# Graph network in two layers: the low copy a chunk later, the x product and the row keys earlier

**Trace summary.** How to read it: one execution, slowest core, us unless ns; L and a number is a source line. 1 busy time by engine, 2 the same in 40 slices (tenths; PEclk the granted TensorE clock), 3 DMA queues, 4 the chain that set the end, 5 groups by cost and what they waited for, 6 DMA issues and landing times.

```text
span 925.6 us, 21030 instructions
## 1 busy us (share of the span) xinstructions
PE 848.0 (92%) x8962; PEld 756.9 (82%) x8962; DVE 772.8 (83%) x1043; ACT 502.0 (54%) x924; POOL 98.0 (11%) x77
## 2 busy tenths in 40 slices
PE   2263999999999999999999999799999999999996
PEld 2252888899888898888898888688889889888985
DVE  6997999999999999999999972477666766766885
ACT  1579588888888888888888873111110111111011
POOL 6880203003030030000000000000000000000000
PEclk9855999999999999999999999899999999999999
DMA  4541434346443464433454300776677667667750
GB/s 108 118 158 54 165 146 172 150 195 246 157 171 152 161 236 194 163 146 151 178 215 180 148 13 13 203 288 225 238 288 262 231 257 291 235 236 289 261 207 18
DMA packets 38596, 169.42 MB, mean 183 GB/s; under 512 B 8140, under 2 KB 21651, under 8 KB 35552
## 3 DMA queue, kind: packets, MB, share of 16 engines
q1 hardware_dynamic: 32188, 160.25, 45.8%
q0 software_dynamic: 6000, 6.48, 2.9%
q10 hardware_dynamic: 308, 1.28, 0.5%
HBM read 87.93 MB, written 80.00 MB: 181 GB/s over the span
## 4 chain that ended last, share of the span: by engine, by line
PE 50%; DVE 31%; issue 6%; ACT 5%; POOL 4%; DMA 2%; SPq 0%; DVEq 0%; ACTq 0%; POOLq 0%
PE ps L1281 27%; DVE work L732 11%; DVE work L725 11%; PE ps L1155 9%; PE ps L1144 5%; DVE work L740 4%; POOL tab L483 3%; ACT ring L952 2%; PE ps L1245 2%; PE ps L1246 2%; DMA tab<-dst 1%; ACT tab L963 1%; PE ps L1251 1%; PE ps L1250 1%; DMA tab<-dst,row_i 1%
## 5 line engine op out<-in xcount | busy, mean ns | idle before, releaser
L1144 PE MATMUL ps<-work 128*128 128x106 f16 x3125 | 431.1, 216 | 47.2 <-ACT ring L952 28.9
L1155 PE MATMUL ps<-ring,tab 125*128 125x250 f16 x2500 | 416.8, 272 | 0.7 <-ACT ring L957 0.7
L952 ACT ACTIVATE ring<-ps 128x848 f16<-128x848 f32 x375 | 330.4, 884 | 76.2 <-PE ps L1144 69.6
L1144 PEld LDWEIGHTS ps<-work 128*128 128x128 f16 x3125 | 286.2, 101 | 70.9 <-ACT ring L952 32.7
L1281 PE MATMUL ps<-ring,tab 125*128 125x250 f16 (+1 forms) x2500 | 277.0, 270 | 0.0
L1281 PEld LDWEIGHTS ps<-ring,tab 125*128 125x128 f16 (+1 forms) x2500 | 242.7, 97 | 28.7 <-issue 0.3
L1155 PEld LDWEIGHTS ps<-ring,tab 125*128 125x128 f16 x2500 | 244.4, 98 | 25.1 <-ACT ring L957 0.9
L725 DVE TENSOR_TENSOR work<-iota_row,mch 128x3906 f16<-128x3906 f16 x100 | 223.5, 2235 | 0.9 <-PE ps L1144 0.4
L732 DVE TENSOR_TENSOR work<-iota_w,mch 128x1550 f16<-128x1550 f16 x200 | 188.3, 984 | 0.0
L813 DVE TENSOR_TENSOR work<-work,ring 125x3250 f16<-125x3250 f16 (+1 forms) x92 | 161.7, 1780 | 0.0
L1093 ACT ACTIVATE tab<-ps,bg 128x250 f32<-128x250 f32 x25 | 11.7, 470 | 154.5 <-PE ps L1246 154.5
(11 more groups left out here) (167 smaller groups left out, 594.7 us busy)
## 6 DMA issues: line engine op xcount, KB each, us to landing
adjacency<-ring SPq DMA_DIRECT2D x23, 2937.5 KB
ring<-adjacency SPq DMA_DIRECT2D x46, 812.5 KB, 6.4
ring<-adjacency SPq DMA_DIRECT2D x46, 750.0 KB, 8.9
adjacency<-ring SPq DMA_DIRECT2D x23, 183.1 KB
h_turned<-hst SPq DMA_DIRECT2D x25, 125.0 KB, 1.9
tab<-h_turned SPq DMA_DIRECT2D x25, 125.0 KB, 2.0
out<-x_sb SPq DMA_DIRECT2D x25, 125.0 KB
x_sb<-x SPq DMA_DIRECT2D x3, 560.0 KB
```

The lines of the kernel that those rows point to most:

```text
L952: act.activation(to(x * 2 * u, 2, x), ps[:, s:s + 2, 0:x * SLOTS].rearrange("p b (x h) -> p h b x", h=SLOTS), ACT.Copy).then_inc(sem("evac ...
L1144: last = pe.matmul(ps[:, 2 * (u % 2) + i // BANKW, o:o + WCOLS], lohot[:, s, k, :], combo[:, s, k, :], start=True, stop=True)
L1155: mm = pe.matmul(psD[c % 2], tabv[0][P, h, s, :], adj[c % 2][P, h, :], start=i == 0, stop=i == 2 * BLOCKS - 1)
```

**Old kernel.**

| stretch, us | what runs | PE busy | DVE busy | ACT busy |
|---|---|---|---|---|
| 0 to 925.6 | all | 848.0 | 772.8 | 502.0 |
| 220 to 300 | build | 78.96 | 79.54 | 69.28 |
| 380 to 460 | build | 78.95 | 79.52 | 69.36 |
| 560 to 600 | end of build, start of layer 1 | 35.13 | 14.47 | 7.71 |
| 600 to 925 | layer 1 | 317.13 | 229.60 | 43.72 |

**Task.**

```python
h = relu(layernorm(x))
# layer 0: degree-normalised sum over edges, then a linear map
norm = clip(segment_sum(ones, src), 1.0) ** -0.5
x = x + relu(segment_sum((h * norm)[src], dst)) @ W0.T + b0
# layer 1: messages, their sum, a GRU cell
h = relu(layernorm(x))
msg = h[src] @ W_msg.T + b_msg + edge_embed[edge_type]
m = segment_sum(msg, dst)
gi, gh = m @ W_ih.T + b_ih, h @ W_hh.T + b_hh
r, z = sigmoid(gi_r + gh_r), sigmoid(gi_z + gh_z)
n = tanh(gi_n + r * gh_n)
x = x + (1 - z) * n + z * h
```

**Patch.** On ScalarE the aggregate copy comes before the evacuation of unit 0 and not behind it; the low copy of a chunk comes behind unit 0 of the next chunk and not behind unit 15 of its own; the row keys come behind unit 1 and not behind unit 7, in every third chunk. On TensorE the x product moves from window 22 to window 14, and the low product from window 121 to window 6 of the next chunk.

```diff
             for c in range(CHUNKS):
+                if c >= 2:
+                    post0_aggr_scalar(act, c - 2)
                 steps = turn_scalar_steps(act, c + 1) if c + 1 < CHUNKS else iter(())
                 for u in range(UNITS):
                     evacuate(act, c, u)
...
-                    if c >= 2 and c % AHEAD == 2 and c + AHEAD + 1 < CHUNKS and u == 7:
+                    if c >= 2 and c % AHEAD == 2 and c + AHEAD + 1 < CHUNKS and u == 1:
                         row_keys(act, c + AHEAD + 1, min(AHEAD, CHUNKS - c - AHEAD - 1))
...
                     if c >= 2:
-                        if u == 0:
-                            post0_aggr_scalar(act, c - 2)
+                        if u == 0 and c >= 3:
+                            post0_low_scalar(act, c - 3)
...
-                        if u == UNITS - 1:
-                            post0_low_scalar(act, c - 2)
+            post0_low_scalar(act, CHUNKS - 3)
             post0_scalar(act, CHUNKS - 2)
...
-        POST0 = {22: post0_x_tensor, 89: post0_turn_tensor, 104: post0_table_tensor, 121: post0_low_tensor}
+        POST0 = {14: post0_x_tensor, 89: post0_turn_tensor, 104: post0_table_tensor}
...
+                    if c >= 3 and w == 6:
+                        post0_low_tensor(pe, c - 3)
                     if c >= 2 and w in POST0:
                         POST0[w](pe, c - 2)
...
+            post0_low_tensor(pe, CHUNKS - 3)
             pe.wait_ge(sem("evac"), UNITS * CHUNKS)
```

**Outcome.** The edit cost 0.96% of the run time.

The changed kernel takes 937.85 us (median of 4 runs, 936.38 to 938.54), against 928.48 us for the kernel before beside it: ratio 1.0096, 95% interval [1.0081, 1.011]. The change costs 9 us. The profiled execution has a span of 934.5 us.

A forecast was written before the change was run, and what follows sets the result against it. The prediction took in-order TensorE's time per chunk as deciding: 928.4 + 10 (new wait and low product) - 3.5 (row keys) - 1.5 (hidden by VectorE) = 933.5 us, range 926 to 939 us.

The forecast's parts named there:

- The new wait: At window 14 of a chunk, TensorE's x product waits for ScalarE's low copy: about 0.35 us in each of 22 chunks.
- The low product: At window 6, behind TensorE's wait for unit 14's evacuation, it is no longer hidden: +0.1 us per chunk, 2.4 us together.
- The row keys: Their copy at unit 1 falls into ScalarE's idle time, removing TensorE's 0.6 us waits: perhaps 3.5 us gained in seven chunks.
- What VectorE hides: In the first half, VectorE's pace may hide about 1.5 us of the loss.
- The way to the other side: Low copy ready at window 14, no new wait; 2.4 us of low products against 4.2 us of removed waits: 926.6 us.

**Why the prediction was right in the outcome, and which terms were off.**

The main cause of the outcome: with the x product at window 14 and the low copy behind unit 0 of the next chunk, TensorE stands still before the x product at 22 seams of two chunks, 0.47 us each. With its matmuls, which then take 0.06 to 0.07 us longer (no run shows why), a seam costs 0.53 us, and 22 make 11.7 us; some 2.5 to 3 us of it VectorE's pace hides, and the kernel took 937.85 us against 928.48. With the x product alone put back to window 22, or with the low product and copy alone put back into their own chunk, the kernel took 0.9999 and 0.9991 of the time before, against 1.0096 with both moves.

- **The new wait (right, somewhat small).** The forecast followed ScalarE's order at the seam, unit 15, aggregate, unit 0, low copy, and let TensorE resume 2.0 us after the first window of the chunk. It resumed 1.99 us after it (506.00 to 507.99). The wait was put at 0.35 us and is 0.47: the x product was reached about 0.1 us earlier than forecast, as the low product ahead of it adds nothing. The Trainium skill, in "Perfetto Trace Analysis", section "Per-instruction lifecycle", says that the spread of a semaphore lies outside the recorded windows. The trace fits that: the low copy ends at 507.84, and the x product that waited for it starts 0.15 us later.
- **The wait can't simply be left out.** The x product writes the PSUM bank that the low copy reads, in other columns and on the same partitions. The Trainium skill, "PSUM — Partial Sum Buffer", section "PSUM bank collisions raise a hardware error", says that the hardware neither arbitrates nor stalls there. No run here shows it, and it wasn't tried.
- **The low product (wrong).** Moving it to window 6 was to cost 0.1 us in each chunk. It costs nothing. Window 8 has to wait for the evacuation of unit 15 anyway, which ends at 518.72 us before and at 506.43 after: from the first window of the chunk to the product of window 12 it takes 1.12 us before (518.27 to 519.39) and 1.10 us after (506.00 to 507.10). With the x product back at window 22 and the low product at window 6, chunks 17 to 23 take 116.85 us, 116.93 before. Here the matmul is hidden by the second wait of the seam as well as by the first.
- **The row keys (wrong in cause).** Taking the copy of the row keys from unit 7 to unit 1 was to give 3.5 us in seven chunks, since TensorE's 0.6 us of waits in such a chunk were put down to it. The kernels with the row keys at unit 1 and no wait at the x product gained nothing; every third chunk stayed at 20.0 to 20.1 us. What is late there is also VectorE's norm factors: ScalarE waits 0.49 us for them before it can evacuate again, and TensorE waits for the evacuation. With VectorE's load cut by 1.2 to 1.3 us per chunk, and the row keys at unit 1, the third chunks fell to 19.47 us. In the kernel before, the copy of the row keys delays ScalarE until just the time when the factors come: it is free at 353.94 us, and the factors are ready at 353.97. So with the copy moved away ScalarE waits for VectorE and is as late. Where VectorE is not the limit, in the changed kernel, the place of the copy does count: at unit 7 and not at unit 1 it costs 1.7 us by the trace (0.33 us in each of five chunks). No run has the copy at unit 7, less work for VectorE and no wait at the x product, so what the copy would cost there isn't shown.
- **What VectorE hides (too small).** The forecast took TensorE's time per chunk for what decides, and put the cover by VectorE at 1.5 us. With less work for VectorE (most of its edge type one-hots left out), the step from the x product at window 22 to the changed kernel is 935.99 - 924.37 = 11.6 us; with its full work it is about 9 us (by the time of chunks 2 to 24, 11.9 and 8.8 us). Until chunk 17 VectorE held the kernel at 59.0 us for three chunks, against 60.0 of the new pace; behind it TensorE alone made 19.49 against 20.01. So VectorE hides some 2.5 to 3 us.

In sum, 10 - 3.5 - 1.5 = +5 us was forecast and +9 measured. Of the 10 us, 7.7 were for the wait and 2.4 for the low product; measured were 11.7 and nothing. VectorE's pace hides 2.5 to 3 and not 1.5. The errors of these three terms nearly cancel, which is luck. The gain of 3.5 us that was booked for the row keys did not exist against the kernel before, and it makes up most of the 4.4 us by which the measured time lies over the forecast of 933.5. The direction came from a mechanism that the runs confirm; the time lay in the range of 926 to 939 us, near its top.

The way to the other side, no new wait and 926.6 us, asked for the low copy to be ready at window 14. It is not, and the x product starts 0.47 us late. Even where it was made ready, by putting the low product and low copy back into their own chunk, the kernel took 928.94 us, since VectorE holds the pace up to chunk 17.

**What to carry to other kernels.**

Two harmless moves can meet: one made a consumer earlier, the other made the buffer it needs come free later, and only together they cost 1%. Before you move an operation in an in-order engine, list all it waits for, the freeing of its bank too, and write out the producer's queue up to that point with its durations. And where an engine waits for a second one, look at what the second waited for just before: the row that names ScalarE here had VectorE behind it, as late as the ScalarE copy that was blamed.

**What the runs showed that was not expected.**

- VectorE, 99.4% busy (79.5 of 80 us), bound the kernel although TensorE, 98.7% busy, was shown waiting for it only once from 100 to 545 us, for 0.4 us. The limit went through ScalarE: with the x product at window 22 it shows as a wait of 0.49 us for the norm factors and one of 0.41 us for an evacuation. In the kernel before even that first wait was not shown, as the copy of the row keys stood in its place.
- Adding 0.47 us of stall at one place made all chunks alike (20.01 us) and took the long third chunk away: in the time of the stall VectorE catches up with its unpacking of the keys, and ScalarE's waits for the norm factors from 100 to 545 us are one (0.9 us) where the kernel with the x product at window 22 has six (2.7 us). Part of a new wait is paid with an old one.
- A step of four windows, 14 to 18, gives back 9 us, and four more, 18 to 22, give nothing (ratios 0.9998 and 0.9999).
